# Cross-attention with layer norm: two groups of O in one PSUM bank, and the spread of the maximum in the other

### What does this kernel compute?

```python
qh = (q @ Wq.T).reshape(B, S, H, dh).transpose(0, 2, 1, 3)
kh = (k @ Wk.T).reshape(B, S, H, dh).transpose(0, 2, 1, 3)
vh = (v @ Wv.T).reshape(B, S, H, dh).transpose(0, 2, 1, 3)
scores = jnp.einsum('bhqd,bhkd->bhqk', qh, kh) / math.sqrt(dh)
scores = jnp.where(mask_pad == 0, NEG, scores)
scores = jnp.tril(scores)
scores = jnp.where(scores == 0, NEG, scores)
attw = jax.nn.softmax(scores, axis=-1)
out = jnp.einsum('bhqk,bhkd->bhqd', attw, vh)
out = out.transpose(0, 2, 1, 3).reshape(B, S, E)
out = out @ Wo.T + bo
return layer_norm(out + res, gamma, beta)
```

### What was edited?

The two groups of O of a step now lie side by side in bank Bk, and one ScalarE copy of 512 columns takes both of them (`take_pair`). The maximum is spread into bank A. So the projection that follows P·V in bank A waits for the bias reduction, and the transposes of O into bank Bk wait for the copy of O; before it was the other way round. The wait for the copy of keys or values, which read bank A, moves behind the second P·V group. The first step and the last two keep their layout.

```diff
@@ -103,7 +103,12 @@
 
         A, Bk = m_ps
         O_ps = [Bk[:, 0:S], A[:, 0:S]]
-        max_ps = Bk[:, 0:P]
+        pair_ps = [Bk[:, 0:S], Bk[:, S:2 * S]]
+
+        def max_ps(m):
+
+            return A[:, 0:P] if 0 < m < M - 2 else Bk[:, 0:P]
+
 
 
         last_O = [s_ps[:, 0, 0:S], s_ps[:, 1, 0:S]]
@@ -556,9 +561,9 @@
                 if m == 0:
                     pe.wait_ge(s_const, 1)
                     pe.wait_ge(s_k0, 2)
-                after(pe, s_oa, m)
+                after(pe, s_oa, m - M + 3)
                 pe.wait_ge(s_max, m + 1)
-                nc.tensor.transpose(max_ps, gmax_p[m % 2][:, 0:1].broadcast_to([P, P]), ident[:, :]).then_inc(s_tr, 1)
+                nc.tensor.transpose(max_ps(m), gmax_p[m % 2][:, 0:1].broadcast_to([P, P]), ident[:, :]).then_inc(s_tr, 1)
 
             def pv_early(n, o):
                 g, p, m = n % G, n // G % 2, n // 2
@@ -650,7 +655,7 @@
                     if m == 2:
                         pe.wait_ge(s_v, 2)
                     else:
-                        pe.wait_ge(s_ob, m - 1)
+                        pe.wait_ge(s_bias, m)
                     after(pe, s_yx, b - 2)
                     project_k(b + 1, A)
                 elif m == 1:
@@ -666,23 +671,23 @@
                     pe.wait_ge(s_bias, 1)
                 elif j == 0:
                     after(pe, s_aTc, b - 1)
-                    pe.wait_ge(s_bias, m)
+                    pe.wait_ge(s_ob, m - 1)
                 else:
                     pe.wait_ge(s_attn, (b - 1) * T + 1)
-                pv_early(2 * m - 2, O_ps[0])
-                pv_late(2 * m - 2, O_ps[0])
+                pv_early(2 * m - 2, pair_ps[0])
+                pv_late(2 * m - 2, pair_ps[0])
+                pv_early(2 * m - 1, pair_ps[1])
+                pv_late(2 * m - 1, pair_ps[1])
+
                 if j == 0:
                     pe.wait_ge(s_k, b + 1)
                 elif m == 1:
                     pe.wait_ge(s_k, 1)
                 else:
                     pe.wait_ge(s_v, b + 2)
-                pv_early(2 * m - 1, O_ps[1])
-                pv_late(2 * m - 1, O_ps[1])
-
                 spread_max(m)
 
-                pe.wait_ge(s_ob, m)
+                pe.wait_ge(s_bias, m + 1)
                 if m == 1:
                     project_v(1, A)
                 else:
@@ -693,7 +698,7 @@
                             pe.wait_ge(s_wo, 16)
                         out_project(b - 2, A)
                     if has(b - 1):
-                        pe.wait_ge(s_bias, m + 1)
+                        pe.wait_ge(s_ob, m)
                         o_to_rows(b - 1, j, Bk)
             m = M - 2
             scores(m)
@@ -751,7 +756,7 @@
             pv_early(N - 1, last_O[1])
             pe.wait_ge(s_tri, 3 * M)
             pv_late(N - 1, last_O[1])
-            pe.wait_ge(s_oa, M)
+            pe.wait_ge(s_oa, 3)
             last_rows(2, 0, last_t[1])
             pe.wait_ge(s_last_o, 1)
             last_rows(3, 1, last_t[1]).then_inc(s_last_tr, 1)
@@ -816,6 +821,12 @@
                 act.wait_ge(s_pv, n + 1)
                 after(act, s_t, (b - 1) * T)
                 nc.scalar.copy(o_sb[b % 2][:, g, :], src).then_inc(done, 1)
+
+            def take_pair(m):
+                b, g = (2 * m - 2) // G, (2 * m - 2) % G
+                act.wait_ge(s_pv, 2 * m)
+                after(act, s_t, (b - 1) * T)
+                nc.scalar.copy(o_sb[b % 2][:, g:g + 2, :], Bk[:, :].rearrange("p (g s) -> p g s", g=2)).then_inc(s_ob, 1)
 
             def take_attn(b, bank):
                 act.wait_ge(s_aT, b + 1)
@@ -861,8 +872,11 @@
                         take_k(1, A)
                     else:
                         take_v(b + 1, A)
-                take_o(2 * m - 2, O_ps[0], s_oa)
-                take_o(2 * m - 1, O_ps[1], s_ob)
+                if m < M - 2:
+                    take_pair(m)
+                else:
+                    take_o(2 * m - 2, O_ps[0], s_oa)
+                    take_o(2 * m - 1, O_ps[1], s_ob)
                 if m == M - 1:
                     normalise(L - 2)
                 exp(m, 0)
@@ -905,7 +919,7 @@
             def score_bias(m):
                 dve.wait_ge(s_tr, m + 1)
                 after(dve, s_exp, 2 * m - 2)
-                nc.vector.tensor_reduce(bias[m % 2][:, :], max_ps, AX_X, ALU.max, negate=True).then_inc(s_bias, 1)
+                nc.vector.tensor_reduce(bias[m % 2][:, :], max_ps(m), AX_X, ALU.max, negate=True).then_inc(s_bias, 1)
 
             def score_nonzero(m):
                 dve.wait_ge(s_max, m + 1)
```

### Where does the old version spend its time?

The page is one execution under the profiler, slowest core; times in us unless marked ns, Lnnn a source line. Parts: engine busy times, 40 slices in busy tenths (PEclk is TensorE's granted clock), DMA queues, the critical chain, the costliest instruction groups (busy, mean ns, idle before and its releaser), DMA issues.

```text
span 160.9 us, 3275 instructions
## 1 busy us (share of the span) xinstructions
PE 143.8 (89%) x1233; PEld 94.1 (58%) x1233; DVE 121.5 (76%) x187; ACT 91.5 (57%) x124; POOL 85.1 (53%) x129
## 2 busy tenths in 40 slices
PE   7988999998699998999999999999999997969841
PEld 7766655565366666666656566756666654545510
DVE  6148483858686879868985898688967898989891
ACT  3215756493739381877459564958287745666310
POOL 5000506250533126684847764874577484799980
PEclk9999999999999999999999999999999999999995
DMA  4797100410023001501060013201100100001032
GB/s 134 220 272 220 37 4 0 134 66 0 0 85 115 0 4 16 184 0 65 6 188 7 4 65 124 72 4 65 33 32 4 65 2 0 4 10 57 4 129 68
DMA packets 10832, 10.05 MB, mean 62 GB/s; under 512 B 696, under 2 KB 10816, under 8 KB 10816
## 3 DMA queue, kind: packets, MB, share of 16 engines
q1 hardware_dynamic: 10272, 9.58, 19.3%
q10 hardware_dynamic: 544, 0.26, 0.6%
HBM read 7.74 MB, written 2.10 MB: 61 GB/s over the span
## 4 chain that ended last, share of the span: by engine, by line
PE 70%; DVE 14%; ACT 8%; issue 6%; POOL 1%; DVEq 0%; ACTq 0%
PE m_ps L498 19%; PE m_ps L567 10%; PE m_ps L516 9%; PE s_ps L526 8%; PE m_ps L595 6%; PE m_ps L574 4%; PE s_ps L532 4%; ACT prob L811 4%; ACT o_sb L818 3%; DVE stats L991 3%; PE s_ps L619 3%; PE m_ps L587 2%; DVE y L986 2%; DVE attn L966 2%; PE m_ps L580 2%
## 5 line engine op out<-in xcount | busy, mean ns | idle before, releaser
L902 DVE TENSOR_SCALAR_CACHE_REDUCE s_copy<-s_ps 128x3072 bf16<-128x3072 f32 x16 | 53.7, 3353 | 14.4 <-PE s_ps L526 14.4
L392 POOL TENSOR_SCALAR_AFFINE_SELECT prob<-prob 128x512 f32<-128x512 f32 (+1 forms) x48 | 36.5, 788 | 53.0 <-ACT prob L811 52.9
L811 ACT ACTIVATE prob<-s_ps,bias 128x2048 f32<-128x2048 f32 (+1 forms) x32 | 47.6, 1538 | 5.7 <-DVE bias L908 5.7
L526 PE MATMUL s_ps<-qz,kT_b 32*128 32x256 f32 (+1 forms) x192 | 31.8, 481 | 2.3 <-ACT prob L811 1.7
L913 DVE TENSOR_TENSOR all_nonzero<-s_copy,all_nonzero 128x3072 bf16<-128x3072 bf16 x14 | 24.5, 1748 | 0.0
L526 PEld LDWEIGHTS s_ps<-qz,kT_b 32*128 32x128 f32 x192 | 15.4, 183 | 13.6 <-ACT prob L811 7.9
L532 PE MATMUL s_ps<-qz,kT_b 32*128 32x256 f32 x128 | 22.5, 426 | 0.1
L567 PE MATMUL m_ps<-prob,v 128*32 128x256 f32 x240 | 19.2, 391 | 0.0
L498 PE MATMUL m_ps<-xT_b,wq 128*128 128x256 f32 x64 | 17.0, 407 | 1.9 <-ACT o_sb L818 1.2
L818 ACT COPY o_sb<-m_ps 128x256 f32<-128x256 f32 x30 | 11.2, 372 | 9.1 <-PE m_ps L574 9.1
L516 PE MATMUL m_ps<-wv,cT_b 128*128 128x256 f32 x64 | 15.9, 392 | 0.4 <-ACT o_sb L818 0.2
(11 more groups left out here) (109 smaller groups left out, 186.2 us busy)
## 6 DMA issues: line engine op xcount, KB each, us to landing
xT_b<-in_xT_dram SPq DMA_DIRECT2D x8, 256.0 KB, 3.4
cT_b<-in_cT_dram SPq DMA_DIRECT2D x8, 256.0 KB, 3.9
x_b<-in_x_dram SPq DMA_DIRECT2D x8, 256.0 KB, 2.8
out_dram<-z SPq DMA_DIRECT2D x6, 256.0 KB, 2.1
out_dram<-y SPq DMA_DIRECT2D x3, 128.0 KB, 1.7
wv<-in_WvT_dram SPq DMA_DIRECT2D x1, 256.0 KB, 3.5
wo<-in_WoT_dram SPq DMA_DIRECT2D x1, 256.0 KB, 6.8
wq<-in_WqT_dram ACTq DMA_DIRECT2D x1, 128.0 KB, 3.6
```

What stands on the lines that cost most here:

```text
L392: pool.affine_select(out=diag, in_=diag, compare_op=ALU.is_ge, fill=0.0, base=0, pattern=[[0, n] for n in free] + [[1, P]], channel_multip ...
L526: return nc.tensor.matmul(s_ps[:, EARLY_BANK[strip], at:at + (heads.stop - heads.start) * S], kT_b[p][rows, j, 0:P], qz[p][rows, j, heads, ...
L811: nc.scalar.activation(prob[m % 2][:, part], s_ps[:, :, :].rearrange("p a n -> p (a n)")[:, part], ACT.Exp, bias=bias[m % 2][:, :], scale= ...
L902: nc.vector.tensor_scalar(s_copy[m % 2][:, :], s_ps[:, :, :].rearrange("p a n -> p (a n)"), SCALE, None, ALU.mult, ALU.max, accum_out=gmax ...
```

### What were the times without the change?

| what | value |
|---|---|
| median of 3 runs | 163.35 us (162.91 to 163.47) |
| time of the profiled execution | 162.65 us |
| its span in the profile | 160.9 us |
| TensorE (PE) busy | 143.8 us, 89% |
| VectorE (DVE) busy | 121.5 us, 76% |
| ScalarE (ACT) busy | 91.5 us, 57% |
| GpSimd (POOL) busy | 85.1 us, 53% |
| chain that ended last | PE 70%, DVE 14%, ACT 8%, issue 6% |

### What was predicted before the run?

TensorE was taken to bound the stretch where the change acts. Five output-projection steps (1.15 us) and six query-projection steps (0.4 to 0.8) add 1.5 to 2.0 to 163.35, giving 165.1 us, range 163.8 to 166.1; slower 0.80.

### What happened to the run time?

Change in run time: +1.8%.

The changed kernel takes 166.07 us (median of 4 runs, 165.48 to 166.45) against 163.13 us of the kernel before in the same comparison: a ratio of 1.0177, 95% interval 1.0147 to 1.0207. The profiled execution took 165.48 us with a span of 163.8 us, 2.9 us more than the span before. Each ratio is to the kernel before as measured beside the run. The times leave out one disturbed execution, 172.67 us at a granted clock of 0.85, of the kernel with the new layout in the query-projection steps only.

A forecast was written before the change was run, and what follows sets the result against it.

The forecast's parts named there:

- the wait of the output projection: Output-projection steps: projection waits for the bias reduction, starting about 92.03 instead of 91.80, 0.23 us later; five steps, 1.15.
- The wide copy: Copy of both O groups: about 0.585 us against twice 0.37; moves the exponential 0.06 at most, only with query projection.
- the query-projection step: Steps with the query projection: 0.06 us if the exponential sets the pace, to 0.14 if TensorE does; six, 0.4 to 0.8.
- nothing moves the spread of the maximum forward: Spread of the maximum, all changed steps: already directly followed the second P·V group and the maximum, so no gain was seen.
- The rival way: Second P·V group, no longer waiting for the key/value copy, brings the spread forward 0.3 us in eleven steps: 162.4; faster 0.10.
- the chain behind the projection: After the output projection: its end releases the residual add at 93.93, and the chain goes on over the attention rows.

### Why the sign was right and the size too small

The forecast was slower, 165.1 us in a range up to 166.1, and the kernel took 166.07: 2.9 us more than before where 1.5 to 2.0 were forecast. That the time lies inside the range, by 0.03 us, is luck: nearly half of what the middle steps lose is a delay that the prediction does not have.

**The main cause of the outcome** is that the output projection now waits for the bias instead of the copy of O, and that this small delay moves a VectorE operation (den_ok, the check of the softmax denominators) into a GpSimd operation (xbo, the addition of the output bias to x). From the start of the scan of the scores in step 5 to that in step 15, five pairs of steps, the changed kernel takes 2.52 us longer. With the new layout in the output-projection steps alone, and xbo held back until den_ok is done, it takes 1.14 longer: that is the wait for the bias. With the whole change and xbo held back it takes 1.35 longer, so 0.21 is due to the layout in the query-projection steps. The other 1.17 are gone as soon as xbo is held back; the same edit on the kernel before changes nothing that can be told from zero (162.79 us against 162.85, interval of the ratio 0.9979 to 1.0045). Of the 0.30 lost ahead of step 5, 0.19 is lost in step 2, and the kernel with the new layout in the query-projection steps only loses it there too.

**Right: the wait of the output projection.** The prediction had it wait for the bias reduction, 0.23 us a step and 1.15 in five. From the start of the reduction to the projection the trace has 0.35 us, where it was 0.11, so 0.24 more; and with the new layout in the output-projection steps alone and xbo held back the five pairs take 1.14 longer.

**Right: the wide copy.** The one copy of both groups of O was predicted at 0.585 us and without effect on the output-projection step; it takes 585 ns, and the exponential still starts 0.33 us after the start of the bias reduction, as before. The 2.2 us that ScalarE saves give nothing back: before, a copy of O was in the chain for 0.38 us a step, and the later bias has taken its place.

**Wrong in size: the query-projection step.** The prediction gave it 0.06 to 0.14 us a step, 0.4 to 0.8 in six, and said that nothing moves the spread of the maximum forward. With the new layout in these steps alone, something does in four of the six (steps 4, 8, 10 and 12), where the spread follows P·V: with no wait for the copy of the keys between the two groups of P·V, the last matmuls of the second group start 1.10 us after the first of the first group (81.53 to 82.63), where they took 1.20 in the kernel before (81.38 to 82.58). In such a step the projection comes only 0.05 later and the exponential 0.10 earlier, and the stretch from step 5 to 15 takes 0.01 us longer; the whole is 163.04 us against 162.85, no difference by its interval (0.9989 to 1.0042). The rival way in which the change was to come out faster rested on a shift of 0.3 us in each of eleven steps; the shift is a third of that, and in the output-projection steps, as in step 2, it moves nothing, because there the spread follows the end of the scan, by 0.15 us, before and after the change. (The 162.4 us of that rival were also too high for its own terms: 3.3 us gained less 1.5 to 2.0 lost makes 161.6 to 162.1.)

**Missed: what a later output projection runs into.** The prediction took the chain behind the projection (residual add, statistics, attention rows) as a plain shift. But xbo on GpSimd follows the cuts of the probabilities, which follow the exponential, and the exponential did not move against the bias reduction. So the chain slid by 0.24 us against xbo. Before, den_ok began 0.19 us ahead of xbo, in the tail of the last cut, and took 0.26; after, it began 0.05 behind the start of xbo and took 0.73. The next instruction on VectorE is the scan of the scores, which started 0.65 us after den_ok instead of 0.19. In four of the pairs den_ok went from 0.23 to 0.26 us to 0.71 to 0.73; with xbo held back, it took 0.18.

How long den_ok takes depends on what GpSimd is doing when it starts. Of the 56 in the seven profiled executions, 45 started while a GpSimd instruction ran (a cut, one of xbo's two, or a scaling of the output), and each ended 0.04 to 0.05 us after that instruction, whether this had 0.19 us left or 0.69. The other 11 took 0.18. So den_ok does not run slower beside GpSimd: it waits for the instruction in progress to end, and the small delay exchanged the last 0.19 to 0.22 us of a cut for nearly a whole instruction of xbo.

den_ok reads two operands from SBUF, and so does xbo. The Trainium skill, page "SBUF — State Buffer", section "Who interferes with whom", says that a VectorE instruction with two SBUF inputs contends with a GpSimd instruction that reads SBUF, that the ports they share are an exclusive lock, and that the order of issue decides who blocks. The trace agrees: den_ok started 0.05 us behind xbo and lasted until 0.05 after xbo's first instruction, and the scan, which reads PSUM, took 3.35 us beside xbo or without it. That it is this port and not another shared resource is inferred; the runs show that den_ok waits for GpSimd's instruction and that the overlap with xbo causes the delay.

**Why the late scan costs more with the whole change.** Behind a den_ok that waits for xbo the scan starts about 0.54 us later (0.64 after the start of den_ok instead of 0.10), in four pairs; not all of it counts. With the whole change, 0.21 to 0.23 us are lost in each of the first three of these pairs and 0.53 in the last (18.24 us instead of 17.71), together the 1.17. With the old layout in the query-projection steps, 0.07 to 0.10 are lost in each of the three and the same 0.53 in the last, together 0.79 (1.93 less 1.14). In the last pair step 14 has the old layout in every kernel, and with either layout of the query-projection steps the chain goes through its late scan and the spread behind it. In the other three, with the old layout, the query projection waits for the copy of O and starts 4.41 us after the transposes of the attention rows, with the late scan (80.86 to 85.27) or without it (80.37 to 84.78); only the spread and the exponential wait for the scan. With the new layout it waits for the bias, which waits for the scan, and starts after 4.70 (79.88 to 84.58) instead of 4.46 (80.32 to 84.78). The parts of the change therefore do not add up: from step 5 to 15 the query layout costs 0.01 us alone, 0.21 with the output layout, and 0.59 when the scan is late as well (2.52 less 1.93).

The miss could have been read from the trace of the kernel before: xbo starts there 0.19 us behind den_ok, less than the 0.23 us by which the prediction itself moved the chain in front of it.

### What carries over to other kernels?

Before a buffer is given to another owner, compare when the old and the new reader release it: here a copy that ended 0.06 us before the projection started was exchanged for a reduction that ended 0.18 us after that start. When a change shifts one engine's chain by a few tenths, list what starts on the other engines within that distance, above all GpSimd operations on SBUF beside VectorE operations with two SBUF inputs: here a check that takes 0.18 us by itself took 0.73 and handed the delay on to the long scan behind it. And price the parts of a change together as well as alone, since a wait that costs nothing by itself can become the carrier of another delay.

### What did the runs show of the hardware?

TensorE's granted clock fell for about 3.4 us in the profiled execution of the changed kernel with xbo held back until den_ok was done, in a step in which TensorE had waited 1.44 us for the exponential. Windows of 1 us of that execution (window, length, PE busy with its count, granted clock, DMA share, GB/s):

```profile
39.00:40.00 1.00, 0.66 (x4) 1.00 0.00 0
40.00:41.00 1.00, 0.00 (x0) 1.00 0.00 0
41.00:42.00 1.00, 0.63 (x8) 1.00 0.00 0
42.00:43.00 1.00, 1.00 (x12) 0.59 0.00 0
43.00:44.00 1.00, 1.00 (x12) 0.50 0.00 0
44.00:45.00 1.00, 1.00 (x7) 0.50 0.00 0
45.00:46.00 1.00, 1.00 (x5) 0.70 0.00 0
46.00:47.00 1.00, 1.00 (x6) 1.00 0.95 208
```

0.50 is the lower of the two levels, 1.2 GHz. The clock fell after TensorE had been idle and had begun to work again. It fell at the same place in the profiled executions of the two kernels with the new layout only in the output-projection steps (0.83 on average from 40 to 50 us in all three), and not in those of the kernel before, the changed kernel or the new layout in query-projection steps only (1.00). From the scan of step 2 to that of step 5 the changed kernel with xbo held back takes 27.22 us and the changed kernel 25.65, so the lower clock costs about 1.6 us there. The changed kernel waited 1.43 us for the same exponential, and its clock stayed at 1.00: what decided between the two stays open. The three other executions of the changed kernel had a mean granted clock of 0.980 to 0.984 over the span, against 0.990 in the profiled one, and took 165.72 to 166.45 us against 165.48; where in them the clock was lower isn't shown, since only one has a profile. The kernel before spreads in the same way: 162.0 to 162.5 us at a mean of 0.996 to 0.998, and 162.9 to 163.5 at 0.979 to 0.981.
